# Cross attention on one core: maxima rows joined to the queries in PSUM, pair sums read for two units at once, values taken four tiles at a time, seven quotients moved to the end

## What was changed

The three parts of the negated maxima are now written into a zeroed 128x128 tile per query half (`MP`), in the columns of the rows where they belong. PE multiplies the unit's queries by the identity into a PSUM bank and adds these tiles, turned, to it; ACT copies the whole bank (128x256) to a bf16 tile `QM` of its own, and the scores read that in place of `QP`. For this all rows of `QP` must be finite, so rows 54 to 63 and 118 to 127 are filled with zeros at the end of the first stage. The value sums of an even and an odd unit go to the two halves of the bank `PO`, and ACT copies both after the odd one. The sums of batches 0 to 6 are copied by ACT (numerators to `CAT`, denominators to `DEN`), and DVE makes one reciprocal and one product of all seven after its last maxima. DVE takes the values of four context tiles with one addition in place of four.

```diff
--- before.py
+++ after.py
@@ -577,8 +577,11 @@
             for s in range(2):
                 src = bass.AP(tensor=flat.tensor, offset=b * NCTX, ap=[[B * NCTX, 3], [0, PAIRS], [1, NCTX]])
                 sp.dma_start(k.dC.ap()[b, s, 4 * HD:, :, :], src).then_inc(self.mask_placed, 16)
+        for s in range(2):
+            spare = slice(HALF * s + CROSS_ROWS, HALF * (s + 1))
+            sp.dma_start(k.QP[spare, :, :].bitcast(F32), zeros(k, [HALF - CROSS_ROWS, PAIRS])).then_inc(self.last_in, 16)
         sp.wait_ge(self.mask_placed, 16 * 2 * B)
-        sp.wait_ge(self.last_in, 32)
+        sp.wait_ge(self.last_in, 64)
 
 
 class Middle:
@@ -1165,8 +1168,10 @@
         OT = k.sb("OT", [128, NO, S], stack=st)
         MG = k.sb("MG", [128, 4, 4, 4], stack=st)
         MN = k.sb("MN", [128, 4, 4], stack=st)
-        MP = k.sb("MP", [128, 4, 4, 3], BF16, stack=st)
+        MP = k.sb("MP", [128, 4, QT, 128], BF16, stack=st)
+        QM = k.sb("QM", [128, 2, S], BF16, stack=st)
         REC = k.sb("REC", [128, S], stack=st)
+        DEN = k.sb("DEN", [128, LAST_BATCH, S], stack=st)
         ZERO = k.sb("ZERO", [128, 1], stack=st)
         CN = k.sb("CN", [128, T, D], stack=st)
         CT = k.sb("CT", [128, T * 128], stack=st)
@@ -1182,7 +1187,9 @@
         s_ready, exp_done, pv_done = sem("s_ready"), sem("exp_done"), sem("pv_done")
         o_read, sums_turned, rec_done, sums_done = sem("o_read"), sem("sums_turned"), sem("rec_done"), sem("sums_done")
         qk_in = [sem(f"qk_in{c}") for c in range(4)]
+        sums_taken, all_turned = sem("sums_taken"), sem("all_turned")
         vp_set, zero_made, psum_cleared = sem("vp_set"), sem("zero_made"), sem("psum_cleared")
+        parts_cleared = sem("parts_cleared")
         ctx_in, ctx_turned, ctx_t_taken = sem("ctx_in"), sem("ctx_turned"), sem("ctx_t_taken")
         k_made, k_taken, k_split, k_stored = sem("k_made"), sem("k_taken"), sem("k_split"), sem("k_stored")
         v_made, v_taken = sem("v_made"), sem("v_taken")
@@ -1208,7 +1215,7 @@
                     elif old == "m":
                         pe.wait_ge(m_rows, a + 1)
                     elif old == "c":
-                        pe.wait_ge(sums_done, a + 1)
+                        pe.wait_ge(sums_taken, a + 1)
                     elif old == "T":
                         pe.wait_ge(ctx_t_taken, 4 * a + j + 1)
                     elif old == "K":
@@ -1270,7 +1277,7 @@
                 b, p = batch_of(g)
                 half = slice(HALF * s, HALF * s + CROSS_ROWS)
                 return nc.tensor.matmul(bank[0:rows[t], S * at:S * (at + 1)], k.KP[half, p, 128 * t:128 * t + rows[t]],
-                                        k.QP[half, p, b * S:(b + 1) * S], start=True, stop=True)
+                                        QM[half, g % 2, :], start=True, stop=True)
 
             def last_tile(g, i):
                 tile_product(g, i, 0, take_bank("s", g, i), 0).then_inc(first_half, 1)
@@ -1278,9 +1285,10 @@
             def values(g, i):
                 b, p = batch_of(g)
                 pe.wait_ge(exp_done, T * g + V_BURSTS[i][-1] + 1)
+                at_q = S * (g % 2)
                 if i == 0:
-                    if g > 0:
-                        pe.wait_ge(o_read, g)
+                    if g >= 2 and g % 2 == 0:
+                        pe.wait_ge(o_read, g // 2)
                     if p == 0:
                         pe.wait_ge(v_taken, 4 * (b + 1))
                 for t in V_BURSTS[i]:
@@ -1289,23 +1297,25 @@
                         spans = [(t % 2, 0, S)] if t < T - 1 else [(0, 0, S // 2), (1, S // 2, S // 2)]
                         for half, q, w in spans:
                             c = 2 * half + s
-                            last = nc.tensor.matmul(k.PO[32 * c:32 * c + HD + 1, q:q + w],
+                            last = nc.tensor.matmul(k.PO[32 * c:32 * c + HD + 1, at_q + q:at_q + q + w],
                                                     VP[b % 2][0:rows[t], t, 2 * p + s, :],
                                                     PT[(T * g + n) % NP][0:rows[t], S * at + q:S * at + q + w],
                                                     start=(t < 2), stop=(t >= T - 3), skip_group_check=True)
                 last.then_inc(pv_done, 1)
 
             def max_rows(g, i):
+                b, p = batch_of(g)
+                out = take_bank("m", g, i)
+                nc.tensor.matmul(out[:, 0:S], k.IDB[:, :], k.QP[:, p, b * S:(b + 1) * S], start=True, stop=False,
+                                 skip_group_check=True)
                 pe.wait_ge(max_split, 4 * (g + 1))
-                out = take_bank("m", g, i)[:, :].bitcast(BF16)
-                for j in range(4):
-                    r = HALF * (j // 2)
-                    last = nc.tensor.transpose(out[r:r + 3, 128 * (j % 2):128 * (j % 2 + 1)], MP[:, g % 4, j, :],
-                                               k.IDB[:, :])
+                for qt in range(QT):
+                    last = nc.tensor.matmul(out[:, 128 * qt:128 * (qt + 1)], MP[:, g % 4, qt, :], k.IDB[:, :],
+                                            start=False, stop=(qt == QT - 1), skip_group_check=True)
                 last.then_inc(m_turned, 1)
 
             def batch_sums(b, i):
-                pe.wait_ge(o_read, PAIRS * (b + 1))
+                pe.wait_ge(o_read, PAIRS // 2 * (b + 1))
                 head_sums(k, take_bank("c", b, i), lambda g: OT[:, g % NO, :], b).then_inc(sums_turned, 1)
 
             def turn_context(b, i):
@@ -1391,19 +1401,24 @@
                                      ACT.Exp).then_inc(exp_done, 1)
 
             def place_maxima(g, i):
-                b, p = batch_of(g)
                 act.wait_ge(m_turned, g + 1)
-                for s in range(2):
-                    half_m = slice(HALF * s, HALF * s + 3)
-                    last = nc.scalar.copy(k.QP[half_m, p, b * S:(b + 1) * S],
-                                          bank_of("m", g, i)[:, :].bitcast(BF16)[half_m, 0:S])
-                last.then_inc(m_rows, 1)
+                nc.scalar.copy(QM[:, g % 2, :], bank_of("m", g, i)[:, 0:S]).then_inc(m_rows, 1)
 
             def read_sums(g, i):
+                if g % 2 == 0:
+                    return
                 act.wait_ge(pv_done, NV * (g + 1))
                 if g >= NO:
                     act.wait_ge(sums_turned, (g - NO) // PAIRS + 1)
-                nc.scalar.copy(OT[:, g % NO, :], k.PO[:, 0:S]).then_inc(o_read, 1)
+                nc.scalar.copy(OT[:, (g - 1) % NO:(g - 1) % NO + 2, :],
+                               k.PO[:, :].rearrange("p (j n) -> p j n", j=2)).then_inc(o_read, 1)
+
+            def take_sums(b, i):
+                if b < LAST_BATCH:
+                    bank = bank_of("c", b, i)
+                    act.wait_ge(sums_turned, b + 1)
+                    nc.scalar.copy(k.CAT[:, b * S:(b + 1) * S], bank[:, 0:S])
+                    nc.scalar.copy(DEN[:, b, :], bank[:, S:2 * S]).then_inc(sums_taken, 1)
 
             def take_turned(b, i):
                 act.wait_ge(ctx_turned, 4 * b + i + 1)
@@ -1455,7 +1470,8 @@
             act.wait_ge(q_stored, 32 * 4)
             act.wait_ge(k_first, 6)
             act.wait_ge(k_rest, 6)
-            cross_steps({"s": exponentials, "m": place_maxima, "o": read_sums, "T": take_turned, "K": take_keys})
+            cross_steps({"s": exponentials, "m": place_maxima, "o": read_sums, "c": take_sums, "T": take_turned,
+                         "K": take_keys})
 
         @block.vector
         def _(v):
@@ -1486,11 +1502,21 @@
                 nc.vector.tensor_reduce(MN[:, g % 4, :], MG[:, g % 4, :, :], AX.X, ALU.max,
                                         negate=True).then_inc(neg_ready, 1)
 
+            def divide_taken():
+                early = k.CAT[:, 0:LAST_BATCH * S].rearrange("p (b n) -> p b n", b=LAST_BATCH)
+                v.wait_ge(sums_taken, LAST_BATCH)
+                nc.vector.reciprocal(DEN[:, :, :], DEN[:, :, :]).then_inc(all_turned, 1)
+                v.wait_ge(all_turned, 1)
+                nc.vector.tensor_tensor(early, early, DEN[:, :, :], ALU.mult).then_inc(sums_done, 1)
+
             def divide(b, i):
+                if b < LAST_BATCH:
+                    return
+                divide_taken()
                 bank = bank_of("c", b, i)
                 v.wait_ge(sums_turned, b + 1)
                 nc.vector.reciprocal(REC[:, :], bank[:, S:2 * S]).then_inc(rec_done, 1)
-                v.wait_ge(rec_done, b + 1)
+                v.wait_ge(rec_done, 1)
                 nc.vector.tensor_tensor(k.CAT[:, b * S:(b + 1) * S], bank[:, 0:S], REC[:, :],
                                         ALU.mult).then_inc(sums_done, 1)
 
@@ -1499,13 +1525,11 @@
                 v.wait_ge(v_made, 4 * b + i + 1)
                 if i == 0 and b >= 2:
                     v.wait_ge(pv_done, NV * PAIRS * (b - 1))
-                for j, t in enumerate(fours[i]):
-                    m = rows[t]
```

(15 more changed lines are left out.)

## What the kernel has to compute

```python
def _mha(x, ctx, mask, qw, qb, kw, kb, vw, vb):
    q = _split_heads(x @ qw + qb)
    k = _split_heads(ctx @ kw + kb)
    v = _split_heads(ctx @ vw + vb)
    scores = jnp.einsum('bqhd,bkhd->bhqk', q, k) / np.sqrt(D // H).astype(np.float32)
    if mask is not None:
        scores = scores + mask
    probs = jax.nn.softmax(scores, axis=-1)
    out = jnp.einsum('bhqk,bkhd->bqhd', probs, v)
    return out.reshape(x.shape[0], x.shape[1], D)
...
ca = _mha(input_tensor, ctx_tensor, ctx_attn_mask, cq_w, cq_b, ck_w, ck_b, cv_w, cv_b)
```

## Baseline

| | us |
|---|---|
| median of three runs (1274.1 to 1282.16) | 1274.35 |
| the profiled execution: its time | 1277.94 |
| its span | 1275.2 |
| busy over the span: PE / DVE / ACT / POOL | 1055.8 / 1004.2 / 871.7 / 404.2 |
| busy in the stretch 400 to 500 us (inside the cross-attention): PE / DVE / ACT / POOL | 91.52 / 90.10 / 83.81 / 22.25 |
| busy in the stretch 850 to 900 us (its end): PE / DVE / ACT | 33.27 / 23.68 / 23.68 |
| PE in 300 to 840 us: weight loads at the scores (L1272) that waited for ACT's exponentials | 76.1 and 30.0 |
| the same for DVE's division (L1494) | 9.2 |
| DVE's grain maxima (L1473) that waited for PE's grains (L1242) | 39.4 |

### Profiler output for the unedited kernel

The page is one execution under the profiler, slowest core; times in us unless marked ns, Lnnn a source line. Parts: engine busy times, 40 slices in busy tenths (PEclk is TensorE's granted clock), DMA queues, the critical chain, the costliest instruction groups (busy, mean ns, idle before and its releaser), DMA issues. The chain is left out here.

```text
span 1275.2 us, 33084 instructions
## 1 busy us (share of the span) xinstructions
PE 1055.8 (83%) x12028; PEld 578.3 (45%) x12028; DVE 1004.2 (79%) x2587; ACT 871.7 (68%) x1764; POOL 404.2 (32%) x832
## 2 busy tenths in 40 slices
PE   5799995689999999999999999985688869439993
PEld 2344443234444444444444444433344435328883
DVE  7488875588989889898998989965599967766665
ACT  3488883178888888889888888893388845315553
POOL 3211113314150230513215051121623325646662
PEclk8699998689999999999999999998699999659997
DMA  6970004623123132321323203101660021201113
GB/s 162 221 154 35 3 2 119 146 73 77 60 64 97 57 81 66 85 74 46 93 71 91 62 11 101 37 2 33 149 124 3 2 91 60 83 13 41 47 47 117
DMA packets 76647, 92.30 MB, mean 72 GB/s; under 512 B 8463, under 2 KB 62711, under 8 KB 76488
## 3 DMA queue, kind: packets, MB, share of 16 engines
q1 hardware_dynamic: 72392, 83.90, 25.8%
q0 software_dynamic: 2496, 5.12, 1.5%
q10 hardware_dynamic: 1600, 1.18, 0.4%
HBM read 64.37 MB, written 27.02 MB: 72 GB/s over the span
## 5 line engine op out<-in xcount | busy, mean ns | idle before, releaser
L1473 DVE TENSOR_REDUCE MG<-bank 128x1 f32<-128x512 f32 x768 | 481.3, 681 | 55.9 <-PE bank L1242 53.3
L1390 ACT ACTIVATE PT<-bank 128x512 f32<-128x512 f32 (+1 forms) x624 | 335.2, 598 | 46.5 <-PE bank L1272 42.6
L1272 PE MATMUL bank<-QP,KP 54*128 54x256 bf16 (+1 forms) x1664 | 263.9, 274 | 31.8 <-ACT PT L1390 13.9
L1242 PE MATMUL bank<-KP,QP 54*128 54x512 bf16 (+1 forms) x1024 | 266.4, 342 | 11.4 <-DMA KP<-ctx_k_parts 10.7
L1292 PE MATMUL bank<-PT,VP 128*9 128x256 f32 (+1 forms) x2688 | 196.6, 365 | 0.8 <-ACT XT L1390 0.8
L1272 PEld LDWEIGHTS bank<-QP,KP 54*128 54x128 bf16 (+1 forms) x1664 | 93.9, 95 | 193.6 <-ACT PT L1390 90.8
L1554 POOL TENSOR_TENSOR MP<-MN,ZERO 128x4 bf16<-128x4 f32 x128 | 26.4, 206 | 415.2 <-DVE MN L1486 410.2
L1390 ACT ACTIVATE XT<-bank 128x512 f32<-128x512 f32 (+1 forms) x208 | 116.3, 599 | 18.2 <-PE bank L1272 16.4
L896 PE MATMUL bank<-QP,KP 51*128 51x256 bf16 x512 | 95.4, 280 | 34.0 <-ACT QP L827 8.8
L863 PE MATMUL bank<-KP,QP 51*128 51x256 bf16 x512 | 97.7, 287 | 4.5 <-DVE MN L994 1.4
L1292 PEld LDWEIGHTS bank<-PT,VP 128*9 128x9 f32 (+1 forms) x2688 | 76.0, 90 | 55.3 <-issue 20.6
(11 more groups left out here) (282 smaller groups left out, 1994.5 us busy)
## 6 DMA issues: line engine op xcount, KB each, us to landing
KP<-ctx_k_parts SPq DMA_DIRECT2D x128, 100.1 KB
ctx_k_parts<-KPARTS SPq DMA_DIRECT2D x16, 600.4 KB, 6.3
KP<-ctx_k_parts SPq DMA_DIRECT2D x128, 59.4 KB
CN<-in_ctx SPq DMA_DIRECT2D x8, 768.0 KB
RAW<-in_w_gate_up SPq DMA_DIRECT2D x8, 512.0 KB, 3.8
QP<-q_parts SPq DMA_DIRECT2D x20, 192.0 KB
ctx_k_parts<-KPARTS SPq DMA_DIRECT2D x16, 200.1 KB, 5.8
UQ<-bias_table SPq DMA_DIRECT2D x4, 768.0 KB, 8.3
```

The costliest lines, as they stand in the source:

```text
L1242: return nc.tensor.matmul(out, k.QP[half, p, b * S + 128 * qt:b * S + 128 * (qt + 1)], k.KP[half, p, a:a + w], start=True, stop=True)
L1272: return nc.tensor.matmul(bank[0:rows[t], S * at:S * (at + 1)], k.KP[half, p, 128 * t:128 * t + rows[t]], k.QP[half, p, b * S:(b + 1) * S] ...
L1390: nc.scalar.activation(PT[n % NP][0:rows[t], :], bank_of("s", g, t)[0:rows[t], :], ACT.Exp).then_inc(exp_done, 1)
L1473: nc.vector.tensor_reduce(MG[:, g % 4, 2 * s + qt, chunk:chunk + 1], bank[:, :], AX.X, ALU.max).then_inc(m_read, 1)
```

## Measured

The kernel needs nearly the same time, 0.41% more.

The changed kernel took 1283.11 us (median of 20 runs, 1278.71 to 1288.26), the kernel before 1277.98 us beside it (20 runs, 1274.10 to 1282.16). The ratio is 1.0041, with a 95% interval of 1.0028 to 1.0055: a little slower, by 5 us, where 20 us less had been forecast. (The forecast started from the 1274.35 us of three runs; 3.6 us of its distance to 1283 us lie in that.)

What follows compares the result with a forecast made beforehand. PE, DVE and ACT were taken as nearly level, with DVE or ACT bounding particular units. Savings of 3.5 us per batch, 24 us over seven, less perhaps 4 us for PE's product, gave 1254 us, range 1243 to 1267.

Steps and rivals of the forecast that it cites:

- The last two units are bound by 8.05 us of maxima on DVE: Last two units of a batch, 8.95 and 8.20 us: almost no idle time on DVE, some 8.05 us of maxima bound them.
- The division leaves DVE, 2.9 us of work and wait, worth 1.7 us per batch: Unit of 11.35 us: DVE loses reciprocal, product and wait, 2.9 us; ACT's two added copies then bound it, leaving 1.7 us.
- Four additions become one, 0.8 us per batch: DVE's additions of values: four taking 0.88 us become one of about 0.6 us, three times a batch, 0.8 us saved.
- ACT's shorter copies bring 1.0 us per batch in three units bound by ACT: ACT's copies of maxima and value sums: 0.4 us less per unit, counting in three ACT-bound units, about 1.0 us per batch.
- The full-array product takes back perhaps 4 us: PE's maxima product fills all rows and columns, runs beside nothing, and costs perhaps 4 us of the gain.
- The seven quotients fit into the wait at the end: DVE at the end: seven quotients, 14 us with their product, fit into the 17.70 us in which DVE waits.
- The way to the other side: Cross-attention: PE is the true bound, full-array products cost 0.3 us in each of 64 units, DVE's relief becomes waiting; about 1285 us.

## Looking back

### Why the prediction was wrong

**The main cause.** The cross-attention runs in 64 units (a pair of heads in one batch, eight to a batch, p=0 to p=7). PE, which works through its queue in order, sets the pace of nearly every unit, with its own work and its waits for the other engines, and the change gave PE more to do there. The product of all queries with the identity, and the maxima added to it, fill all 128 columns of the array; they cost 0.14 us in each unit, 7.8 us in all. With the maxima rows alone put back to four small turns and two small copies, the kernel took 1273.36 us, ratio 0.9984 to the kernel before where the whole change has 1.0041. With the product made twice, the units of all kinds grew by 0.11 us each, which is the time from that product to the next matmul on PE, and the kernel took 1286.05 us, ratio 1.0089. The change's gains on the other engines were real but small, 8.9 us, and a second cost, the longer copies on ACT (4.7 us, below), took back half of them.

**"The last two units are bound by 8.05 us of maxima on DVE."** This step failed, and with it the sum, which was made of busy time taken off DVE and ACT. The forecast read hardly any idle time on DVE in the units of 8.95 and 8.20 us. In the first of them that reading was wrong:

```profile
475.78 5.47 DVE L1473 TENSOR_REDUCE MG<-bank 128x1 f32<-128x512 f32 x9 [1.10 <-PE bank L1242]
```

DVE waited 1.10 us there for PE's scores, as PE had waited 0.52 us for the keys from DRAM. In the unit of 8.20 us DVE waited only 0.17 us, and yet that unit became longer with PE's work: 8.34 us in the changed kernel, with 0.32 us of waiting on DVE, and 8.45 us with the product made twice, with 0.42 us. DVE's own work was 8.02 to 8.03 us each time. It was level with PE within 0.17 us, but the length was set by PE. The waits of the kernel before said so too: in 300 to 840 us DVE waited 39.4 us for PE's scores, and no matmul of PE waited for DVE to give back a bank of them. The 76.1 us that weight loads of the scores waited for ACT's exponentials misled in the same way: PE still had products under way for most of them and stood idle for 11.2 us.

**"The division leaves DVE, 2.9 us of work and wait, worth 1.7 us per batch."** Mis-sized by half, since it was counted on DVE. What it had cost was PE's wait for the bank that the division reads (PE in the kernel before; the first row is the sums of the heads):

```profile
414.52 1.93 PE L228 MATMUL bank<-OT,SEL 128*32 128x256 f32 x32
418.79 0.28 PE L1272 MATMUL bank<-QP,KP 54*128 54x256 bf16 x1 [0.82 <-DVE CAT L1494]
```

In the changed kernel this wait is gone, and with the divisions back in the loop and nothing else changed it is there again, 0.82 us: the unit took 11.71 us and not 10.83, 0.88 us per batch, and the kernel 1286.63 us, ratio 1.0094. DVE loses more than that, 2.18 us of work, but during the 1.93 us of the heads' sums PE makes no scores for it, and the reciprocal had lain partly in time in which DVE had nothing to do: without the division it waited 2.39 us for scores in this unit, with it 1.23 us.

**"Four additions become one, 0.8 us per batch."** The one addition took 0.69 us against 0.88 us for four, and with four additions again a batch was 0.39 us longer: PE's wait for them is 0.2 us longer in each of the two units of a batch that have it. Half of the term.

**"ACT's shorter copies bring 1.0 us per batch in three units bound by ACT."** Wrong in sign. The copies got as short as forecast, but the units didn't: the maxima's shorter copy was followed by an idle ACT, as here (timeline of ACT in the changed kernel, p=2):

```profile
443.40 0.38 ACT L1405 CAST QM<-bank 128x256 bf16<-128x256 f32 x1
444.34 0.60 ACT L1400 ACTIVATE PT<-bank 128x512 f32<-128x512 f32 x1 [0.56 <-PE bank L1279]
```

And the copy of two units' sums, 585 ns in place of 372 ns, stands in ACT's queue ahead of the exponentials at the one place where PE does wait for them: PE's idle time before the scores that follow it was 0.45 us and not 0.25. Fewer and longer copies had less time in sum and more where it counted. With one copy per unit again, three units of a batch were 0.2 us shorter, 0.62 us a batch and 4.7 us in all, and the kernel took 1273.91 us, ratio 0.9987. In the units without a copy PE's wait stayed at 0.25 us, so nothing came back.

**"The full-array product takes back perhaps 4 us."** The mechanism was right, the size was half of what it is: 7.8 us. It had been said that the product runs beside nothing; what it displaced was not counted, since before, the value products ran beside the four turns, 0.02 us behind the first of them.

**"The seven quotients fit into the wait at the end."** Right: 11.34 + 2.02 us, and DVE still waited 4.94 us.

**The way to the other side** that the prediction named (PE is the true bound, and DVE's relief turns into waiting, about 1285 us) is what happened in its mechanism. That its figure lies close to the measured 1283 us is in part luck: 0.3 us in each of 64 units would be 19 us on top of 1274 us, so the figure holds 8 or 9 us of relief that it doesn't name; the product cost 0.14 us per unit, and the second cost, on ACT, is not in it. It had been left outside the range because the sum was made of busy time taken off engines, not of the waits of the engine that sets the pace.

The sum as it stands, with the forecast's terms in brackets: +7.8 us for the product (+4), +4.7 us for the long copies (-7, both kinds of copies together), -6.2 us for the divisions (-12), -2.7 us for the values (-6). With the first two undone and the last two kept the kernel took 1271.05 us, ratio 0.9945 (0.9924 to 0.9966), 7 us faster than the kernel before. What varies from run to run in the seventh unit of a batch is PE's wait for the next batch's keys from DRAM; why that load comes late in some batches stays open.

### What to carry to other kernels

Where several engines are nearly level, count what a change takes off the engine that sets the pace, or off its waits, and not the busy time that it takes off the others. Which engine that is shows in the list of waits, and when one small piece of work of known length is added to its queue in every unit. A small matmul that runs beside its neighbours can be cheaper than a single large one that does three operations' work. And joining two copies into one saves time in sum, but the joined one stands longer ahead of whatever is next in that queue: place it where nobody waits behind it.

### What was unexpected of the hardware

- PE's busy time did not show work that was added to it: with the product of queries and identity made twice it was 1073.1 us over the span, with 64 matmuls more, against 1073.5 us with one, though each unit was 0.11 us longer. The Trainium skill (Perfetto Trace Analysis, section Identifying the Most-Contended Engine) says that matmul busy share is not a good measure of how close a kernel is to the roofline, since pipelined matmuls look smaller in the trace; this pair of traces agrees.
- The lengths of the units repeat within 0.02 us from batch to batch, with few exceptions and except for the one unit per batch that depends on a load from DRAM, so that a trace resolved 0.14 us per unit, where 20 timed runs spread over 10 us.
- A copy of 3 partitions x 256 took 355 ns on ACT, one of 128 x 256 (float32 to bfloat16) 398 ns, and one of 128 x 256 in float32 372 ns: in these copies the number of partitions hardly counts.
- DVE's reciprocal of 128x1792 from SBUF took 11.34 us, 6.3 ns per column, and of 128x256 from PSUM 1.76 us, 6.9 ns per column, against 2.02 us or 1.1 ns per column for the product of the same 1792 columns.
